# Score matmuls of half height, two tiles of test pixels on the two halves of the array

### Which function is being tuned?

```python
tr = tr / sqrt(sum(tr * tr over channels))       # 256 x 484, per training pixel
te = te / sqrt(sum(te * te over channels))       # 256 x 484, per test pixel
sim = einsum('bij,bik->bjk', te, tr)             # 484 test pixels x 484 training pixels
p = softmax(softmax_temp * sim, axis=3)          # over the training pixels of one image
pmt_down = einsum('mnij,mnj->mni', p, labels_down)
```

### What was edited?

A score matmul now has 64 of the 128 partitions: the test side's and the training side's lower or upper half of a channel chunk. Matmuls are issued in twos, one for tile t on one half and one for tile t + 1 on the other half, into two banks. Tiles 0 and 1 are one group, tiles 2 and 3 the other. In a first turn both groups get the sums of one half, and in a second turn those of the other half with the halves exchanged; a new semaphore `halved` orders the second turn after the first. `scored` is raised by two at the end of each group's second turn, and the wait for free banks is for two tiles.

```diff
--- before.py
+++ after.py
@@ -190,7 +190,7 @@
             sem(k) for k in ("squared", "added", "normed", "root", "mulled", "rounded", "rest"))
         te_squared, te_added, te_heated, te_scaled, te_rounded, te_ready = (
             sem(k) for k in ("te_squared", "te_added", "te_heated", "te_scaled", "te_rounded", "te_ready"))
-        scored, exped, summed = sem("scored"), sem("exped"), sem("summed")
+        halved, scored, exped, summed = sem("halved"), sem("scored"), sem("exped"), sem("summed")
         lab_sum, divided = sem("lab_sum"), sem("divided")
         hot_ready, maxed, lowered = sem("hot_ready"), sem("maxed"), sem("lowered")
         paired, summed_up, lined, evened, mixed, inverted, certified, blended = (
@@ -796,20 +796,35 @@
                 at = (par * CC + c) * PIX + t * JP
                 return part[:, at:at + JP]
-            def scores(q, s, par, t, n):
-                if t == 0:
-                    pe.wait_ge(rounded, q + 1)
-                pe.wait_ge(summed, q * JT + (t + 1))
+            def scores(q, s, par, group, turn, n):
+                t = 2 * group
+                if turn == 0:
+                    if t == 0:
+                        pe.wait_ge(rounded, q + 1)
+                    pe.wait_ge(summed, q * JT + (t + 2))
+                else:
+                    pe.wait_ge(halved, q * 2 + (group + 1))
                 high, low = hi[s % HI], lo[s % LO]
                 for k, (te, c, part) in enumerate([(te_hi, 0, high), (te_hi, 1, high), (te_lo, 0, high), (te_lo, 1, high),
                                                    (te_hi, 0, low), (te_hi, 1, low)]):
-                    if t == 0 and k == 2 and n is not None:
+                    if t == 0 and turn == 0 and k == 2 and n is not None:
                         pe.wait_ge(te_ready, n * CC + CC)
-                    if t == 0 and k == 4:
+                    if t == 0 and turn == 0 and k == 4:
                         pe.wait_ge(rest, q + 1)
-                    mm = pe.matmul(s_bank[(s * JT + t) % BANKS], te_part(te, par, c, t), part[:, c, :],
-                                   start=(k == 0), stop=(k == 5))
-                mm.then_inc(scored, 1)
+                    for tile in range(2):
+                        half = (turn + tile) % 2
+                        rows = slice(half * (P // 2), (half + 1) * (P // 2))
+                        mm = pe.matmul(s_bank[(s * JT + t + tile) % BANKS], te_part(te, par, c, t + tile)[rows], part[rows, c, :],
+                                       start=(turn == 0 and k == 0), stop=(turn == 1 and k == 5))
+                if turn == 0:
+                    mm.then_inc(halved, 1)
+                else:
+                    mm.then_inc(scored, 2)
             def lay_lines(n):
@@ -843,8 +858,9 @@
                     q, n = n2 * TWO + s, n2 * 2 + par
                     if i == 0 and u == 0:
                         pe.wait_ge(te_rounded, n + 1)
-                    for t in range(JT):
-                        scores(q, s, par, t, n if i == 0 and u == 0 else None)
+                    for turn in range(2):
+                        for group in range(JT // 2):
+                            scores(q, s, par, group, turn, n if i == 0 and u == 0 else None)
                     if u == 2:
                         norm(n2 * (TWO // U) + (s // U + 2), (s // U + 2) * U, n + 1 if i == 1 else None)
                         if i == 2:
```

### Where does the old version spend its time?

One profiled execution on the slowest core, in us unless ns is written; L12 is line 12 of the kernel. 1 busy time (PEld: TensorE's weight loads), 2 busy tenths in 40 slices (PEclk: granted clock), 3 DMA queues, 4 the chain that ended last, 5 costly groups with the idle time before them and its releaser, 6 DMA issues.

```text
span 2729.9 us, 60409 instructions
## 1 busy us (share of the span) xinstructions
PE 2680.4 (98%) x16002; PEld 2208.8 (81%) x16002; DVE 2125.8 (78%) x5415; ACT 2115.8 (78%) x4906; POOL 1873.6 (69%) x1236
## 2 busy tenths in 40 slices
PE   7999999999999999999999999999999999999996
PEld 5888888888888888888888888888888888888885
DVE  6877777778777787777877877787777877777775
ACT  6777877777777787777877777777777777777775
POOL 4776767767666676766767667676766766667675
PEclk9999999999999999999999999999999999999998
DMA  8667666666766766676676666666667666676764
GB/s 286 189 182 193 188 191 192 187 197 192 191 193 182 203 188 190 177 195 196 190 192 184 186 185 183 192 190 192 191 177 208 193 190 191 177 209 186 194 175 129
DMA packets 246172, 520.47 MB, mean 191 GB/s; under 512 B 40872, under 2 KB 175888, under 8 KB 245753
## 3 DMA queue, kind: packets, MB, share of 16 engines
q1 hardware_dynamic: 244889, 512.83, 67.4%
q10 hardware_dynamic: 864, 2.97, 0.3%
HBM read 512.18 MB, written 3.52 MB: 189 GB/s over the span
## 4 chain that ended last, share of the span: by engine, by line
PE 97%; issue 1%; DMA 1%; DVE 0%; POOL 0%; ACT 0%; SPq 0%; POOLq 0%; DVEq 0%; ACTq 0%
PE banks L810 93%; PE banks L781 4%; DMA raw_all<-L_conv_train_feats 0%; DMA te_rkb<-rkd 0%; DMA rkd<-rk_rows 0%; PE banks L825 0%; SPq L233 0%; POOL tsc_all L510 0%; DVE lo_all L646 0%; POOL prods L527 0%; POOL terms L541 0%; DVE banks L719 0%; DVE banks L635 0%; DVE banks L721 0%; PE banks L791 0%
## 5 line engine op out<-in xcount | busy, mean ns | idle before, releaser
L670 DVE CUSTOM_DVE_ANT_0 banks<-banks,labb 121x484 f32<-121x484 f32 x1920 | 1270.8, 668 | 553.2 <-ACT banks L400 546.3
L400 ACT ACTIVATE banks<-banks 121x484 f32<-121x484 f32 x1920 | 1078.5, 562 | 571.0 <-PE banks L810 555.0
L810 PE MATMUL banks<-hi_all,te_hi 128*121 128x484 f32 x3840 | 1164.4, 384 | 6.1 <-ACT hi_all L447 5.3
L810 PE MATMUL banks<-lo_all,te_hi 128*121 128x484 f32 x3840 | 1156.2, 382 | 4.2 <-issue 4.2
L810 PE MATMUL banks<-hi_all,te_lo 128*121 128x484 f32 x3840 | 1156.4, 382 | 0.0
L504 POOL TENSOR_TENSOR sumsq<-sq_all 128x484 f32<-128x484 f32 x484 | 597.3, 1234 | 805.5 <-DVE lo_all L646 805.1
L510 POOL TENSOR_TENSOR tsc_all<-raw_all,rkb 128x968 f32<-128x968 f32 x483 | 1102.9, 2283 | 27.4 <-DMA rkb<-rkd 27.4
L810 PEld LDWEIGHTS banks<-hi_all,te_hi 128*121 128x121 f32 x3840 | 694.4, 183 | 158.1 <-issue 19.1
L810 PEld LDWEIGHTS banks<-lo_all,te_hi 128*121 128x121 f32 x3840 | 701.2, 183 | 148.5 <-issue 5.6
L810 PEld LDWEIGHTS banks<-hi_all,te_lo 128*121 128x121 f32 x3840 | 701.1, 183 | 142.4
L646 DVE TENSOR_TENSOR lo_all<-tsc_all,hi_all 128x968 fp32r<-128x968 f32 x481 | 623.3, 1296 | 0.0
(11 more groups left out here) (68 smaller groups left out, 457.2 us busy)
## 6 DMA issues: line engine op xcount, KB each, us to landing
raw_all<-L_conv_train_feats SPq DMA_DIRECT2D x494, 484.0 KB, 7.3
rkb<-rkd SPq DMA_DIRECT2D x485, 242.0 KB, 6.8
labb<-labd SPq DMA_DIRECT2D x482, 228.8 KB
te_both<-L_conv_test_feat SPq DMA_DIRECT2D x17, 484.0 KB, 8.9
te_both<-L_conv_train_labels SPq DMA_DIRECT2D x32, 226.9 KB, 3.7
rkd<-rk_rows SPq DMA_DIRECT2D x260, 2.8 KB
te_rkb<-rkd SPq DMA_DIRECT2D x17, 242.0 KB, 5.7
one<-quotd SPq DMA_DIRECT2D x68, 58.6 KB
```

The costliest lines, as they stand in the source:

```text
L400: act.activation(bank, bank, ACT.Exp, accum_out=column(den, par, s, t)).then_inc(exped, 1)
L670: dve.tensor_tensor_reduce(out=s_bank[(s * JT + t) % BANKS], in0=s_bank[(s * JT + t) % BANKS], in1=labb[s % LAB][:, :], scale=1.0, scalar=0.0,
L810: mm = pe.matmul(s_bank[(s * JT + t) % BANKS], te_part(te, par, c, t), part[:, c, :], start=(k == 0), stop=(k == 5))
```

### What were the times without the change?

| | |
|---|---|
| time, median of 3 runs | 2732.17 us (2732.05 to 2732.92) |
| the profiled execution: time; span in the profile | 2732.06 us; 2729.9 us |
| busy share: TensorE matmul, weight load, VectorE, ScalarE, GpSimd | 98%, 81%, 78%, 78%, 69% |
| first and last start of a score matmul | 33.0 us and 2704.3 us, so 5.56 us for each of 480 images |
| granted clock of TensorE, whole run; 1500 to 1600 us | 0.996; 1.00 |
| chain of waits: score matmuls; norm matmuls | 93%; 4% |

### What was expected?

TensorE waiting for late PSUM banks was to bound it: 3.6 us + 11.5 steps of 0.218 us = 6.1 us, plus 0.15 and 0.15, 6.4 against 5.56 us; over 480 images 400 us more, less a little: 3,100 us, range 2,950 to 3,900 us.

### Did it help?

Slower: a run takes 14.9% more time than it did.

The changed kernel takes 3142.95 us (median of four runs, 3130.28 to 3145.44) against 2732.55 us: 1.149 times the time of before, 95% interval 1.147 to 1.151.

A forecast was written before the change was run, and what follows sets the result against it.

The forecast's parts named there:

- Two matmuls at once: Score matmuls on TensorE: 48 of half height, at best two at once, make 24 steps of about 0.218 us an image.
- The two dear rivals: On TensorE: halves one after the other, 48 x 0.218 us, over 5,000 us; 183 ns loads in single file, 4,300 us; no separate chances.
- The loop of release: PSUM banks of tiles 0 and 1, needed by next image's tiles 2 and 3: 3.6 us + 11.5 steps = 6.1 us.
- The additions: Added to the 6.1 us an image: inverse root steps and longer rests 0.15 us, norm matmuls outlasting the wait 0.15 us.
- The step that missed: From image to whole run: 0.8 us each over 480 images is 400 us, less a little for overlap, giving 3,100 us.
- The discount of 35 us: Taken off the 400 us for the whole run: "a little", if overlap hides part of a TensorE step; no size given.

### Why was the prediction right?

**The cause of the loss.** The changed kernel is 15% slower because two of the six PSUM banks come back too late, and only for a small part because the matmuls became dearer. Matmuls are issued in two turns over all four tiles, so tiles 0 and 1 are complete only after 18 of an image's 24 steps (a step is two matmuls side by side), and tiles 2 and 3 of the next image need their banks 12 steps, 2.6 us, later. ScalarE and VectorE need 3.09 us from the first exponential to the end of the second weighing. TensorE waited for a weighing 392 times, 266 us of idle matmul time by the profile; counted from start to start, with the slower step behind each wait, that is 376 us of the 410 us lost. Matmuls of full height in the same order took 3109.34 us, and the changed kernel with ScalarE's square and VectorE's rest moved behind this path took 2788.39 us; the same two moves left the kernel before at 2731.66 us.

**Two matmuls at once.** The prediction took it from the norm matmuls, 267 ns each and yet about 30 ns of busy time each, that matmuls on different parts of the array overlap, and put a step of two halves at 0.218 us, as one matmul of full height. Four of them start in 0.44 us in the changed kernel: right. The Trainium skill, TensorEngine Tiling (Array Packing), section Key Properties, says that different tiles can execute loads and matmuls in parallel; the trace agrees, with two weight loads of 180 ns in each step of 0.22 us. The two dear rivals (matmuls one after the other, over 5,000 us, and loads in single file, 4,300 us) did not come. The 4,300 us leave out the norm matmuls: 48 x 0.183 us and 0.3 us an image with 60 us of ends would be 4,420 us.

**The loop of release.** It was put together from one image of the trace before: 3.09 us from exponential to weighing, 0.41 us from the last matmul's start to the exponential, 0.1 us for the signal, 11.5 steps of matmuls. That made 6.1 us; the trace after has 6.07 us, and the part on ScalarE and VectorE is again 3.09 us in images without steps of the inverse root (3.28 us with them). The exponential starts 0.42 us after its last matmul, and the signal takes 0.05 us. From the first matmul of tiles 2 and 3 to the last of tiles 0 and 1 it is 2.51 us, as 11.5 steps make, but it is made up differently: 11 steps, and 0.10 us more because the first four matmuls behind a wait need 0.53 us instead of 0.44 us. The Trainium skill, TensorEngine Tiling (Array Packing), section PSUM Bottleneck, says that tiling speeds up TensorE but not the evacuation of PSUM; here TensorE was not sped up, and yet the evacuation still became the limit, because the scores are ready later.

**The additions.** The steps of the inverse root and longer rests were put at 0.15 us an image, the norm matmuls that outlast the wait at 0.15 us. By the distance of the first weighings of successive images (medians), a plain image takes 6.09 us, one with steps of the inverse root 6.27 us (half of the images, 0.09 us on the average) and one with norm matmuls 6.89 us (one in six, 0.13 us). So the additions are 0.22 us, put 0.08 us too high. Over the whole run an image took 6.42 us, forecast 6.4 us. The turns of the program's loop, which the sum did not have, add 39 us in the run (the three images around each, beyond the medians of their kinds), 0.08 us an image. That the total still agreed so well is luck: two errors cancel.

**The step that missed.** 0.84 us an image (6.4 - 5.56) over 480 images is 403 us, 3,135 us; measured were 0.85 us an image (6.418 - 5.565, by the starts of score matmuls). The prediction wrote 0.8 us and 400 us (0.8 us itself would be 384 us), took off "a little if overlap hides part of a step", and said 3,100 us. Overlap hid nothing: from the second step of tiles 2 and 3 to the end of the image, where nothing is waited for, a step takes 0.219 us (median over the images), and 0.220 us before. And half height costs time at each turn of the loop: between the changed kernel and matmuls of full height in the same order, 29 of 35 us lie in the three images around the turns. The discount of 35 us was the wrong part of the sum; without it the forecast would have been 8 us low instead of 43 us.

### What carries over to other kernels?

Before reordering the engine that bounds a kernel, ask when its results become complete and when their buffers are needed again, and set the distance in steps against the time of the engines behind it. Here an order that finished all four tiles late in the image made a loop of release of 6.1 us around work of 5.3 us, and 1.05 us of it was other work that stood between one exponential and the next weighing; moving that work behind the release gave 355 of 410 us back. Halving the height of matmuls whose contraction fills the array buys nothing even if they run side by side: the same number of steps is left, with twice the instructions.

### What did the runs show of the hardware?

Two float32r matmuls of 64 x 484 on the upper and lower half of the array start at the pace of one of 128 x 484, 0.22 us for the two, with two weight loads of 180 ns in the same time. The two of a step start close together (0.011 us apart in the median). At the granted clock of 0.50, which is 1.2 GHz, a step takes 0.403 us, and that is 484 columns at one a cycle; at 2.4 GHz this would be 0.202 us, an estimate, but a step takes 0.219 us, and two halves side by side do not win the other 17 ns back. The Trainium skill, TensorE: Matmul & The Clock Gate, section Back-to-back issue gap, gives N / 2.4 + 2.5 ns for isolated matmuls, which would be 204 ns here as an estimate; the measured 0.22 us decides, for full and for half height.

With 27,522 instead of 16,002 matmuls in the whole run, and as many weight loads, the instruction queue's traffic rose from 2.47 to 3.93 MB. With two gaps of 1.9 us at a start of the loop's body the granted clock fell from 1.00 to 0.50, which is 1.2 GHz, for about 7 us; with full height in the same order the windows around the turn at 1179 us show 1.00 throughout. That the gaps come from fetching instructions is argued from the traffic, from waits that nothing else ends, and from the time of the instruction queue's packets of 16 KB: around the turn at 1578 us they start at 1575.23 and 1578.87 us and take 0.93 and 1.03 us, and the gaps end 1.8 and 1.4 us after they landed. Full height in the same order has packets of the same size around its turn, at 1176.36 and 1179.43 us, and at none of its seven turns do the last matmul of one body and the first of the next start more than 0.57 us apart, against 1.75 to 2.23 us with half height. No run isolates the cause.
